# Two-layer attention and feed-forward kernel: ffn0's norm two steps ahead, its last group in the second attention, ternary units on VectorE alone

### What does this kernel compute?

```
x = x + L0_xattn(layernorm(x), ctx)      # 16 batches x 100 tokens x 512; 16 heads, 361 keys
x = x + L0_ffn(layernorm(x))             # ternary weights, below
x = x + L1_xattn(layernorm(x), ...)      # causal, 16 heads of 32
x = x + L1_ffn(layernorm(x), ...)        # 32 experts, top 8

def ternary_quant(w):                    # groups of 64, bfloat16
    scale = clip(mean(abs(w_g)), 1e-8, None)
    q = clip(round(w_g / scale), -1, 1)
    return w + (q * scale - w)

def L0_ffn(x):
    gate, up = split(x @ ternary_quant(w_gate_up).T)
    return rms_norm(silu(gate) * up) @ ternary_quant(w_proj).T
```

### What was edited?

The two GpSimd products of a ternary unit go to VectorE, which now does a unit's six operations in one chain. Unit 0 of each chunk is made in the last pass of the score loop and unit 1 right behind it; the ten others stay in the section, with sums in two PSUM banks by turns instead of one. The output buffer is cut in three and the shared space laid out anew, so that loads begin one step earlier. In ffn0 the norm row is written two steps before its transpose, the statistics are spread over steps, and the last of a chunk's four row additions comes in the next chunk's first steps. The last chunk's norm moves into steps 2 to 5 of the second attention, its moments ahead of the low parts of the weights.

```
-    UNITS_OF = ((0, 1), (2, 3, 4), (5, 6), (7, 8, 9), (10, 11)), ((0, 1), (2, 3), (4,), (5, 6), (7, 8), (9,), (10,), (11,))
+    UNITS_OF = ((2, 3), (4, 5), (6,), (7, 8), (9, 10), (11,)), ((2,), (3, 4), (5,), (6, 7), (8,), (9, 10), (11,))
...
+    def ternary(self, dve, j, k, bank):
+        s, m, a, g = (v[:, k, :] for v in (self.s, self.m, self.a, self.g))
+        self.nc.vector.tensor_scalar(s, bank, 1.0 / QG, QS_MIN, ALU.mult, ALU.max).then_inc(self.scaled.sem, 1)
+        self.nc.vector.scalar_tensor_tensor(m, s, Q_SPLIT, a, ALU.mult, ALU.is_lt).then_inc(self.masked.sem, 1)
+        self.nc.vector.tensor_tensor(m, m, s, ALU.mult).then_inc(self.stepped.sem, 1)
+        self.nc.vector.tensor_tensor(m, m, a, ALU.subtract).then_inc(self.made.sem, 1)
+        self.nc.vector.tensor_tensor(s, a, m, ALU.add).then_inc(self.made.sem, 1)
+        self.nc.vector.tensor_tensor(self.o[k][:, :], s, g, ALU.mult).then_inc(self.final.sem, 1)
...
-        self.nc.gpsimd.tensor_tensor(self.m[:, k, :], self.m[:, k, :], self.s[:, k, :], ALU.mult
-        self.nc.gpsimd.tensor_tensor(self.o[:, k, :], self.s[:, k, :], self.g[:, k, :], ALU.mult
...
+        def sums_at(u):
+            return tb[1][:, :] if u % 2 else sbank[:, 1, :]
...
-                    sp.wait_ge(p_free.sem, p_free.after(c * STEPS + STEPS - 2))
+                    sp.wait_ge(p_free.sem, p_free.after(c * STEPS + STEPS - 3))
...
+                        if s == STEPS + 2:
+                            ternary(c, 0)
                         if more and s == STEPS + 2:
                             query_lo(c + 1, 2)
                             against_lo(c + 1, 1)
...
+                    ternary(c, 1)
...
-NORM_AT = (6, 8, 10, 12)
+NORM_AT, TURN_AT, LOW_AT = (6, 8, 10, 12), (8, 10, 12, 14), (9, 11, 13, 15)
...
-                ln.statistics(dve, NCH - 1)
-                for b in range(CB):
-                    ln.norm(dve, (NCH - 1) * CB + b, b % 2, b)
-                    ln.low(dve, (NCH - 1) * CB + b, b % 2)
...
+NORM2_FROM = 2
...
+        if 0 <= s - NORM2_FROM < CB:
+            order += [("ln2", BATCH - CB + s - NORM2_FROM)]
...
             def _(dve):
+                for b in range(CB):
+                    ln2.moments(dve, BATCH - CB + b, b)
+                ln2.before_root(dve, 0)
...
+                ln2.after_root(dve, 0)
...
+                    if 0 <= s - NORM2_FROM < CB:
+                        norm2_row(s - NORM2_FROM)
...
+                    if 0 <= s - NORM2_FROM < CB:
+                        norm2_low(BATCH - CB + s - NORM2_FROM)
```

More of the change, by code:

```diff
@@ L206, in before_root @@
     def before_root(self, dve, g):
-        nc, st = self.core.nc, self.st
-        mean_sum, diff, m2, mean, d2, var = (self.t[:, k, :] for k in range(6))
+        nc, st = self.core.nc, self.st[:, 0:self.group, :]
+        mean_sum, diff, m2, mean, d2, var = (self.t[:, k, 0:self.group] for k in range(6))
         done = self.counted(dve, g, [0])
@@ L221, in after_root @@
         nc = self.core.nc
-        var, std, r0, q, rstd = (self.t[:, k, :] for k in range(5, 10))
+        var, std, r0, q, rstd = (self.t[:, k, 0:self.group] for k in range(5, 10))
         done = self.counted(dve, g, [7])
@@ L565, in __init__ @@
         self.scaled, self.masked = Steps(core, "tern_scale", depth=1), Steps(core, "tern_mask")
-        self.made, self.stepped = Steps(core, "tern_magnitude", per=2), Steps(core, "tern_step")
+        self.stepped, self.made = Steps(core, "tern_step"), Steps(core, "tern_magnitude", per=2)
         self.final = Steps(core, "tern_final", depth=D)
+        self.o = [None] * D
+        self.s = core.sb(ctx, "tern_s", [P, D, DIM], BF16)
+        self.m = core.sb(ctx, "tern_m", [P, D, DIM], BF16)
+        self.o[0] = core.sb(ctx, "tern_o0", [P, DIM], BF16)
+        self.w = core.sb(ctx, "tern_w", [P, D, DIM], F32)
+        self.o[1] = core.sb(ctx, "tern_o1", [P, DIM], BF16)
         self.a = core.sb(ctx, "tern_a", [P, D, DIM], BF16)
         self.g = core.sb(ctx, "tern_g", [P, D, DIM], BF16)
[L570 to L573, removed]
+        self.o[2] = core.sb(ctx, "tern_o2", [P, DIM], BF16)
         self.bytes = D * DIM * (5 * 2 + 4)
@@ L583, in to_scratch @@
         sp.wait_ge(self.final.sem, self.final.after(n))
-        sp.dma_start(self.core.ternary[:, n, :], self.o[:, k, :]).then_inc(self.saved[k].sem, 16)
+        sp.dma_start(self.core.ternary[:, n, :], self.o[k][:, :]).then_inc(self.saved[k].sem, 16)
     def round_off(self, act, j, k):
@@ L614, in magnitude @@
-    def magnitude(self, dve, j, k):
-        n = j * self.D + k
+        self.nc.vector.scalar_tensor_tensor(m, s, Q_SPLIT, a, ALU.mult, ALU.is_lt).then_inc(self.masked.sem, 1)
+        dve.wait_ge(self.masked.sem, self.masked.after(n))
+        self.nc.vector.tensor_tensor(m, m, s, ALU.mult).then_inc(self.stepped.sem, 1)
         dve.wait_ge(self.stepped.sem, self.stepped.after(n))
-        self.nc.vector.tensor_tensor(self.m[:, k, :], self.m[:, k, :], self.a[:, k, :], ALU.subtract
-                                     ).then_inc(self.made.sem, 1)
+        self.nc.vector.tensor_tensor(m, m, a, ALU.subtract).then_inc(self.made.sem, 1)
@@ L632, in attention0 @@
+        dve.wait_ge(self.made.sem, self.made.after(n))
+        dve.wait_ge(self.rounded.sem, self.rounded.after(n))
+        dve.wait_ge(self.saved[k].sem, self.saved[k].room(j))
+        self.nc.vector.tensor_tensor(self.o[k][:, :], s, g, ALU.mult).then_inc(self.final.sem, 1)
 def attention0(core, w_ternary, ln_next):
@@ L667, in attention0 @@
         pad = tern.bytes // (3 * 4 * 4)
-        assert pad >= KEYS and (STEPS - 2) % 3 == 2 and tern.D * DIM <= 4 * pad
+        assert pad >= KEYS and STEPS % 3 == 1
         pr = core.sb(ctx, "pr", [P, 3, 4, pad], F32)[0:SEQ, :, :, 0:KEYS]
@@ L799, in values, with spread @@
                     last.then_inc(pv.sem, 1)
+                def spread(c, u):
+                    if u >= 2:
+                        pe.wait_ge(tern.scaled.sem, tern.scaled.after(c * KT * D + u - 2))
+                    tern.spread_sums(pe, *place_of(c, u), sums_at(u))
                 def output(c, i, first=0, last=HALF):
@@ L816, in output @@
                         if j in spread_at:
[L817 to L820, removed]
+                            spread(c, spread_at[j])
                         op = nc.tensor.matmul(ob[m % 2][:, 0:CH], w[:, h, f], cT[:, a, h, :],
@@ L827, in output_rows @@
                     pe.wait_ge(o_copied.sem, o_copied.after(c * KT + m))
-                    if m >= 2:
-                        pe.wait_ge(rows_added.sem, rows_added.after(c * KT + m - 2))
+                    if m == KT - 1:
+                        pe.wait_ge(tern.scaled.sem, tern.scaled.after((c + 1) * KT * D - 1))
+                    elif m:
+                        pe.wait_ge(rows_added.sem, rows_added.after(c * KT + m - 1))
                     for bi in range(CB):
-                        last = nc.tensor.transpose(tb[m % 2][0:SEQ, bi * P:(bi + 1) * P],
+                        last = nc.tensor.transpose(rows_bank(m)[0:SEQ, bi * P:(bi + 1) * P],
                                                    oT[:, m % 2, bi * SEQ:(bi + 1) * SEQ], core.ident[:, :])
@@ L871, in _ @@
                             turn(c, s - 2, 2)
+                    spread(c, 1)
                     if more:
                         for i in range(5):
+                            queries(c + 1, i + 3)
                             output(c, i)
@@ L907, in exps @@
                         act.wait_ge(tern.final.sem, tern.final.after(c * KT * D - 1))
-                    if c and s == 1 and e == 0:
-                        for k in range(D):
-                            act.wait_ge(tern.saved[k].sem, tern.saved[k].after(c * KT - 1))
+                    if c and s < D and e == 0:
+                        act.wait_ge(tern.saved[s].sem, tern.saved[s].after(c * KT - 1))
                     act.wait_ge(peak.sem, peak.after(c * 2 * STEPS + 2 * s + e))
@@ L979, in _ @@
                     else:
-                        for m, units in enumerate(((3, 4), (5, 6, 7), (8, 9, 10), (11,))):
+                        for m, units in enumerate(((3, 4, 5), (6, 7, 8), (9, 10, 11), ())):
                             round_off(c, *units)
@@ L990, in normalise @@
                                             ALU.mult).then_inc(weighed.sem, 1)
[L992 to L1001, removed]
+                for n in range(NCH * STEPS):
+                    normalise(*divmod(n, STEPS))
             @block.vector
@@ L1044, in add_rows, with ternary @@
                     rows = x[:, c * CB:(c + 1) * CB, m * P:(m + 1) * P]
-                    nc.vector.scalar_tensor_tensor(rows, tb[m % 2][0:SEQ, :].rearrange("p (b f) -> p b f", b=CB),
+                    nc.vector.scalar_tensor_tensor(rows, rows_bank(m)[0:SEQ, :].rearrange("p (b f) -> p b f", b=CB),
                                                    1.0 / N_SCALE, rows, ALU.mult, ALU.add).then_inc(rows_added.sem, 1)
```

(123 more changed lines are left out.)

41 lines of the change are left out of this document (19 added, 22 removed).

### What did one profiled run look like?

How to read it: one execution, slowest core, us unless ns; L and a number is a source line. 1 busy time by engine, 2 the same in 40 slices (tenths; PEclk the granted TensorE clock), 3 DMA queues, 4 the chain that set the end, 5 groups by cost and what they waited for, 6 DMA issues and landing times. The chain is left out here.

```text
span 2034.5 us, 37416 instructions
## 1 busy us (share of the span) xinstructions
PE 1663.3 (82%) x12183; PEld 1025.8 (50%) x12199; DVE 1228.3 (60%) x2620; ACT 1063.7 (52%) x2656; POOL 755.3 (37%) x576
## 2 busy tenths in 40 slices
PE   3778979979979877988986687654489999999993
PEld 2545746646646644545544354443345555555551
DVE  3756786786786785787786567766633333333332
ACT  2336745746736724675664567542634444444441
POOL 2443544454453450000000123121156666666661
PEclk9679999999999997999999799776589999999996
DMA  6650020020020136777675201011348888878767
GB/s 186 220 173 9 20 90 16 29 83 14 32 81 14 36 112 255 241 253 235 211 247 192 83 2 34 26 34 43 110 99 170 176 188 175 180 161 193 167 120 230
DMA packets 139809, 251.20 MB, mean 123 GB/s; under 512 B 26038, under 2 KB 77494, under 8 KB 139266
## 3 DMA queue, kind: packets, MB, share of 16 engines
q1 hardware_dynamic: 110306, 203.82, 31.3%
q0 software_dynamic: 29344, 45.29, 13.7%
HBM read 175.00 MB, written 99.61 MB: 135 GB/s over the span
## 5 line engine op out<-in xcount | busy, mean ns | idle before, releaser
L2577 PE MATMUL g_ps<-ring,xT 128*128 x1572 | 302.0, 327 | 4.0 <-issue 3.5
L2526 POOL DMA_INDIRECT acc<-rows,slot_rows x131 | 207.8, 1587 | 138.6 <-ACT rows L2659 55.5
L988 POOL TENSOR_TENSOR pr<-pr,sm 100x1444 f32<-100x1444 f32 x64 | 166.3, 2598 | 202.2 <-DVE sm L1027 202.2
L2683 DVE SCALAR_TENSOR_TENSOR hf<-sg,g_ps 128x192 f32<-128x192 f32 x131 | 46.4, 354 | 240.4 <-ACT sg L2632 190.4
L2599 PE MATMUL d_ps<-ring,hT 128*128 (+1 forms) x655 | 190.3, 383 | 1.5 <-ACT hT L2645 1.4
L2577 PEld LDWEIGHTS g_ps<-ring,xT 128*128 128x128 f16 x1572 | 141.3, 98 | 77.5 <-issue 13.1
L2516 POOL DMA_INDIRECT xg<-xtab,slot_sources x131 | 138.8, 1059 | 86.9 <-issue 79.3
L1022 DVE TENSOR_REDUCE sm<-s_banks 100x2 f32<-100x722 f32 x128 | 115.8, 905 | 75.7 <-PE s_banks L766 75.2
L913 ACT ACTIVATE pr<-s_banks,sm 100x361 f32<-100x361 f32 x256 | 142.3, 568 | 31.1 <-DVE sm L1022 27.0
L821 PE MATMUL o_bank<-cT,N_hi 128*128 128x400 f16 x512 | 132.8, 340 | 13.8 <-DVE cT L1037 5.7
L766 PE MATMUL s_banks<-kvp,qp 128*100 128x361 f16 x768 | 138.3, 317 | 6.7 <-ACT pr L913 4.7
(11 more groups left out here) (315 smaller groups left out, 4017.1 us busy)
## 6 DMA issues: line engine op xcount, KB each, us to landing
split_f<-in_gu SPq DMA_DIRECT2D x64, 384.0 KB, 4.1
split_gu<-split_o SPq DMA_DIRECT2D x64, 384.0 KB, 2.8
ring<-split_gu SPq DMA_DIRECT2D x32, 768.0 KB
head<-in_head SPq DMA_DIRECT2D x16, 864.0 KB, 5.6
tern_w<-in_tern SPq DMA_DIRECT2D x48, 256.0 KB, 2.9
split_f<-in_down SPq DMA_DIRECT2D x32, 384.0 KB, 4.0
split_d<-split_o SPq DMA_DIRECT2D x32, 384.0 KB, 3.1
ring<-split_d SPq DMA_DIRECT2D x32, 256.0 KB
```

The lines of the kernel that those rows point to most:

```text
L988: nc.gpsimd.tensor_tensor(pr[:, s % 3], pr[:, s % 3], small[:, s % 3, 2, :].unsqueeze(2).to_broadcast([SEQ, 4, KEYS]), ALU.mult).then_inc( ...
L2526: nc.gpsimd.indirect_dma_start(out=core.acc[i % NACC][:, :], out_offset=bass.IndirectOffsetOnAxis(ap=core.slots[:, i:i + 1], axis=0), in_= ...
L2577: last = nc.tensor.matmul(g_ps[i % 2][:, 0:2 * INTER], xT[:, i % 2, a * KT + k, :], ring(i, (2 * k + w) * 2 * INTER, 2 * INTER), start=((k ...
```

### How long did it take before?

| what | us |
|---|---|
| profiled execution, its own time | 2036.3 |
| its span | 2034.5 |
| busy PE / VectorE / ScalarE / GpSimd | 1663.3 / 1228.3 / 1063.7 / 755.3 |
| last ternary section, 708 to 752 (44.0 us): busy PE / VectorE / GpSimd | 37.5 / 36.8 / 27.3 |
| ffn0, 780 to 1110 (330.0 us): busy PE / VectorE / ScalarE | 288.8 / 240.2 / 200.3 |
| ffn0, the same stretch: DMA engines' busy share, rate | 0.72, 237 GB/s |
| ScalarE's waits for split_f, 800 to 1110 | 12.1 and 7.5 |
| ffn0's last row addition ends | 1108.3 |
| last norm: statistics start, last operation ends | 1110.1, 1125.8 |
| first projection of the second attention starts | 1130.4 |
| a norm row / its low part on VectorE, its copy on ScalarE | 0.54 / 0.57, 0.50 |

### What did the forecast say?

The prediction took TensorE as the engine with work throughout the first attention, stopped by VectorE and ScalarE at ternary weights. Savings of 20 (first attention) + 13 (ffn0) + 7 (last norm, net) = 40 us gave 2027 - 40 = 1987 us, 8 in 10 between 1973 and 2005.

### What happened to the run time?

New time over old: 0.9751, so faster.

The changed kernel takes 1977.9 us, median of four runs (1975.4 to 1985.8), against 2027.7 us for the kernel before beside it: ratio 0.9751, 95% interval 0.9718 to 0.9784, so about 50 us less. The predicted time was 1987 us. In every experiment the kernel before ran again beside the variant, and the ratio is of those two.

A forecast was written before the change was run, and what follows sets the result against it.

The forecast's parts named there:

- First attention: forecast 20 us: In the first attention, 20 of TensorE's 31.6 us of stops for VectorE and ScalarE at the ternary weights come back.
- 31.6 us on ternary tiles: TensorE's stops in the first attention where ternary weights are made: 17.8 + 8.2 + 5.6 us, 20 expected back.
- a unit would cost VectorE 3.1 instead of 3.5 us: Ternary unit in the first attention: one VectorE chain, 0.68 + 0.69 + 4 x 0.42 = 3.1 us, against about 3.5.
- ffn0: forecast 13 us: Inside ffn0's chunks, two steps of lead and the late row addition save 13 us, allowing for the expert splitting stream.
- the 20 us of waits: In ffn0, about 20 of the 24 us of TensorE stops inside the chunks should go; 13 were counted.
- The last norm: 13 us for the gap forecast: Last norm leaves the 22 us gap before the second attention's first projection: about 16 less 2, counted as 13 us.
- Its cost in the second attention: forecast 6 us: The moved last norm costs 4 x 1.6 us in second-attention steps where VectorE and ScalarE are busy: 6 back, net 7.
- The rival: VectorE's products take 1.25 us even without GpSimd: unit 6.1 us, time about 2130 us; slower by over 1% given 0.04.

### Why was the prediction right, and where its steps missed?

The time came out at 1977.9 us, 9 below the forecast 1987 and inside its range of 1973 to 2005. That the number is this near is in part luck: by stage of the profiled pair the forecast was off by 16 us in the first attention, by 4 the other way in ffn0 and by 6 in the second attention. In all it was 18.5 us short of the pair, and 10 us short by medians. The main cause is the new schedule of the ternary units: with it, and GpSimd's two products kept, the first attention fell from 608.9 to 581.3 us; with VectorE doing all six operations and the old schedule it fell only to 603.1 us, and that kernel as a whole was no faster than before (ratio 1.0014, 0.9992 to 1.0035). With the new schedule and all six on VectorE it took 572.6 us. The rest of the gain is the norm's change: alone, without any of the ternary part, it gave 2000.0 us beside 2029.7.

- **First attention: forecast 20 us, measured 36.3.** The waits of TensorE that I summed (31.6 us on ternary tiles) did mark the right place, and nearly all came back; I had kept a third in hand. Two more waits that also went had been left out: 3.5 us of the sums for ScalarE and 5.7 us of the output product for VectorE's context tile. Together they were 40.8 us, and the changed kernel shows 5.8 + 1.0 in their place: 34.0 us less.
- **The reason given for it was wrong: that a unit would cost VectorE 3.1 instead of 3.5 us.** I took the slow form of two operations, which they have while GpSimd works beside them, for all 48 units. Their means before were 948 and 928 ns, between extremes of 691 to 1204 and 424 to 1262 ns:

```profile
L605 DVE SCALAR_TENSOR_TENSOR tern_m<-tern_s,tern_a 128x512 bf16<-128x512 bf16 x48 | 45.5, 948 | 1.7
L620 DVE TENSOR_TENSOR tern_s<-tern_a,tern_m 128x512 bf16<-128x512 bf16 x48 | 44.6, 928 | 1.7
```

  The ternary groups on VectorE sum to 45.5 + 44.6 + 32.8 + 24.3 = 147.2 us before and 33.2 + 4 x 20.4 + 32.8 = 147.6 us after. The two added products cost just what the faster forms gave, so no VectorE time was saved. What was gained is its place: with the two early units of each chunk put back into the section the first attention took 588.8 us, so moving them into the end of the score steps is worth 16.2 us. A second sum bank, the other order of queries, outputs and ScalarE's part, and the earlier loads are worth 14.3 us together (603.1 to 588.8); how they share it was not tried.
- **A silent GpSimd is worth 6 to 9 us, and more once VectorE does all six operations.** Moving the two products off GpSimd gave 5.8 us in the old order (608.9 to 603.1) and 8.7 in the new one (581.3 to 572.6). With all six on VectorE in the new order and as much GpSimd work beside them that nobody waits for, the first attention took 612.6 us: all of the 36 us was lost again.
- **ffn0: forecast 13 us, measured 9.0, for another reason than the one given.** I took 7 us off the 20 us of waits because of the DMA stream of the expert splitting. The change to the norm alone brought ffn0 from 327.8 to 309.4 us, 18.4 us less, with the stream at 254 GB/s, so the stream was no limit. About 9 us were then taken back by the ternary part, in a stage without ternary work. All five profiled kernels with the products in VectorE's program (2716 instructions) have 19 packets in one of the instruction queues during ffn0 (72 or 73 in the whole span against 62, so nearly all of the added ones fall there), and ffn0 is 7.5 to 12.3 us longer than in its counterpart with 8 packets; the three with 2620 instructions have 8. Putting the products back on GpSimd and keeping the schedule gave 308.4 us. In the five with 19 packets VectorE stood for 4.3 to 9.4 us in one or two waits in ffn0 that nothing released, and in the other three there is no such wait. In the changed kernel it was 8.6 us in two, one of them right at the start of a chunk.

Waits, one gap and the instruction queue in ffn0 of the changed kernel:

```profile
DVE hf L1413 <- issue: 8.6, 2, 4.8
...
906.90 0.57 DVE L1413 SCALAR_TENSOR_TENSOR hf<-sg,up_ps 128x400 f32<-128x400 f32 x1 [4.75 <-issue]
...
q14 instruction: 19, 0.16, 0.1%
```

The same queue in ffn0 with the products back on GpSimd:

```profile
q14 instruction: 8, 0.07, 0.1%
```

That these packets are VectorE's instructions, fetched again at the loop's jump back because the loop now lies elsewhere among the fetched blocks, is an inference. The Trainium skill, Runtime: NRT & Kernel Launch, section Instruction fetch mechanics, says that a taken branch to a target outside the two blocks held forces a fetch before execution goes on. The 19 packets against 8 fit it. A kernel that shifts the loop and changes nothing else was not tried, so the cause of these 9 us stays open.

- **The last norm: 13 us for the gap forecast, 13.5 measured** (22.1 to 8.6 us, and about the same in each of the kernels that move it). The forecast took 16 us from the norm's statistics to its last operation, less 2, and wrote 13 where that gives 14. Its moments and statistics stand for 3.9 us ahead of the weights' low part, of which ScalarE's cast of those weights would have taken 1.9 in any case; the 2.0 left are the 2 us that the forecast took off. ScalarE's cast, then VectorE:

```profile
1063.67 1.91 ACT L1874 ACTIVATE w_q<-w_f 128x2048 f16<-128x2048 f32 x1 [4.87 <-PEq L1261]
...
1060.16 1.12 DVE L1456 SCALAR_TENSOR_TENSOR x_rows<-row_ps,rms,x_rows 100x128 f32<-100x128 f32 x4
1063.68 2.47 DVE L184 BATCH_NORM_STATS2 ln_st<-x_rows 100x6 f32<-100x512 f32 x4 [2.40 <-PEq L1261]
1067.59 2.29 DVE L2003 SCALAR_TENSOR_TENSOR w_q<-w_f,w_q 128x2048 f16<-128x2048 f32 x1
```

- **Its cost in the second attention: forecast 6 us, measured 0.3 in this pair** (355.6 to 355.9 us), and some 2 to 3 us by the estimate below. I added the durations of the norm row, its copy and its low part to four steps because VectorE and ScalarE were the busy engines. But VectorE waits in each step for ScalarE's last exponential. The peaks of scores, which begin a step on VectorE, the last of those waits, and the window of the last of the four steps (columns as above) before:

```profile
1164.16 1.81 DVE L1998 TENSOR_REDUCE sm<-s_banks 100x16 f32<-100x1600 f32 x1
...
1186.39 1.82 DVE L1998 TENSOR_REDUCE sm<-s_banks 100x16 f32<-100x1600 f32 x1 [2.63 <-PE s_banks L1757]
...
1196.22 1.81 DVE L1998 TENSOR_REDUCE sm<-s_banks 100x16 f32<-100x1600 f32 x1
...
1202.76 0.57 DVE L2014 TENSOR_REDUCE sm<-pr 100x4 f32<-100x400 f32 x1 [2.11 <-ACT pr L1878]
...
1205.52 1.81 DVE L1998 TENSOR_REDUCE sm<-s_banks 100x16 f32<-100x1600 f32 x1
...
1196.22:1205.52 9.30, 6.95 (x135) 4.55 (x134) 7.12 (x14) 7.58 (x33) 2.87 (x2) 1.00 0.01 2
```

and after, with the norm row ahead of the wait and its low part at the end of the step:

```profile
1102.18 1.81 DVE L2026 TENSOR_REDUCE sm<-s_banks 100x16 f32<-100x1600 f32 x1
...
1106.52 0.54 DVE L2085 TENSOR_SCALAR ln_h<-x_rows,ln_t 100x512 f32<-100x512 f32 x1
1108.72 0.57 DVE L2042 TENSOR_REDUCE sm<-pr 100x4 f32<-100x400 f32 x1 [1.66 <-ACT pr L1894]
...
1142.66 0.56 DVE L2091 TENSOR_TENSOR hT_lo<-t_bank,hT_hi 128x400 f16<-128x400 f32 x1
1143.41 1.82 DVE L2026 TENSOR_REDUCE sm<-s_banks 100x16 f32<-100x1600 f32 x1 [0.18 <-PE s_banks L1762]
...
1133.36:1143.41 10.05, 7.56 (x139) 5.04 (x140) 8.15 (x16) 8.21 (x34) 2.87 (x2) 1.00 0.01 2
```

The norm row went into what had been idle time: the wait fell from 2.1 to 1.7 us. The low part did not: no wait is left behind it but 0.18 us. So at the same granted clock of 1.00 a step takes 10.05 us instead of 9.30, and 0.75 us in three or four steps is the estimate of 2 to 3 us. The pair hides it. Its four steps took 41.4 us before and 41.2 after, but at granted clocks of 0.92 and 0.99: before, VectorE once waited 2.63 us for TensorE's scores, after at most 1.22. With the old norm and a better clock (0.94; the products on VectorE in the old order) the four steps took 39.3 us. Over all profiled kernels the second attention took 352.6 to 356.5 us without the norm in it (three) and 355.8 to 361.2 with it (five).

The rival, that the 1.25 us form is how VectorE runs these products in any case (about 2130 us), is refuted: all four took 424 to 427 ns at every one of the 48 units.

The stages sum to 36.3 + 9.0 + 13.5 - 0.3 = 58.5 us in the profiled pair, and to its 58.1 with 1.7 us less ahead of the first attention and 2.1 more in the experts. The pair's execution of before was 9 us over its median; by medians the change is worth 50 us.

### What carries over to other kernels?

When an operation moves from one engine to another, sum the receiver's groups by their means over all repetitions, not by one slow instance, and ask in which stretch the work lands: here the same 147 us of VectorE work gave 6 us in the old order and 36 in the new. Split such a change into its place and its engine before believing in either; the engine half gained 8.7 us in one stage, a later one was about 10 us longer with it, and the kernel without it was no slower (ratio to before 0.9701 against 0.9751, with overlapping intervals). Work added to a step costs nothing where a longer wait follows it on its engine, as behind the norm row; where none follows, as behind the low part, it costs its time. Compare two such steps at the same granted clock.

### What did the runs show of the hardware that was not expected?

- A VectorE bfloat16 tensor_tensor of 128 x 512 on SBUF tiles takes 0.42 us, and 1.14 to 1.26 us when it starts while a GpSimd operation of that size is running; one begun 0.04 us ahead of it kept its 0.42 us.
- 96 more instructions in VectorE's program ahead of a loop went with 7.5 to 12.3 us more in the stage of that loop, and with 19 packets instead of 8 in an instruction queue there.
